# Part of the second norm's work on the keys is issued in the next part of the kernel: a retention and transformer layer on eight cores

## The diff under test

The steps of the second norm are split by their work: 65% is spread over the steps of the output product as before, and 35% over the pieces of the query part. After each piece, VectorE issues its norm operation behind the square of that piece, and ScalarE issues the matching one behind the copy of that piece, where it waits for VectorE's. The order of the norm's steps is unchanged, so the slots' 16 remain in the output product.

```diff
+NORM_Q = 0.35
...
@@ act_s3
-        while k < len(todo):
+        while k < share[N]:
             self.act_norm(act, k, todo[k])
             k += 1
...
     def norm_shares(self):
-        todo, N = self.norm_steps(), 4 * self.r.OT
+        todo, N, Q = self.norm_steps(), 4 * self.r.OT, H * self.r.NR
         work = [x[3] + 200 for x in todo]
         share, k, done = [0], 0, 0
-        for n in range(1, N + 1):
-            while k < len(todo) and done + work[k] <= sum(work) * n // N:
+        for n in range(1, N + Q + 1):
+            part = (1 - NORM_Q) * n / N if n <= N else 1 - NORM_Q * (N + Q - n) / Q
+            while k < len(todo) and (n == N + Q or done + work[k] <= sum(work) * part):
                 done += work[k]
                 k += 1
             share.append(k)
+        assert share[N] >= CT
         return share
...
     def act_q(self, act):
+        todo, share, N = self.norm_steps(), self.norm_shares(), 4 * r.OT
         for n in range(H * r.NR):
...
             act.wait_ge(s["fq"], c.at("fq", n))
             act.activation(b.q[:, h, c0:c0 + cw], b.ps[5 + n % 3][:, 0:cw], AF.Copy,
                            scale=float(P) ** -0.5).then_inc(s["qe"], c.up("qe", n))
+            for i in range(share[N + n], share[N + n + 1]):
+                self.act_norm(act, i, todo[i])
...
     def dve_q(self, dve):
+        todo, share, N = self.norm_steps(), self.norm_shares(), 4 * r.OT
...
             dve.tensor_tensor(b.q2[n % 3][:, 0:cw], q, q, op=ALU.mult).then_inc(s["q2"], c.up("q2", n))
+            for i in range(share[N + n], share[N + n + 1]):
+                self.dve_norm(dve, i, todo[i])
```

## The computation

```python
xn = _layernorm(x)                                  # first norm
s = _L0_attn_ref(xn, ...)                           # ends with: silu(x @ w_g) * yn @ w_proj
# transformer layer on hidden_states = xn
def transformer_layer(x, ...):
    xn = layer_norm(x, ln1_scale, ln1_bias)         # the second norm
    q = (xn @ wq.T).reshape(B, S, H, DH)            # needed for the routed tokens only ("slots")
    k = (xn @ wk.T).reshape(B, S, H, DH)            # needed for all tokens
    v = (xn @ wv.T).reshape(B, S, H, DH)
    ...
output = jnp.where(d == 0, out0, jnp.where(d == 1, out1, out2))
...
g = _silu(_L0_ffn_ref(xn, ...))
x = x + s * g
```

## The kernel as it stood

| | before |
|---|---|
| median of 3 runs | 1939.57 us (1927.78 to 1941.12) |
| profiled execution, its own time | 1937.55 us |
| its span (core 0, the slowest) | 1935.4 us |
| spans of the even cores 0, 2, 4, 6 | 1935.4, 1912.8, 1921.7, 1929.5 us |
| spans of the odd cores 1, 3, 5, 7 | 1892.1, 1889.0, 1887.0, 1883.5 us |
| core 0, output product | 715 to 902 us |
| core 0, slots' query part | 902 to 962 us |
| PE / PEld / DVE / ACT / POOL busy, share of the span | 90 / 61 / 58 / 43 / 10% |
| mean granted TensorE clock, core 0 | 0.956 |

### One profiled run, no edit

One profiled execution on the slowest core, in us unless ns is written; L12 is line 12 of the kernel. 1 busy time (PEld: TensorE's weight loads), 2 busy tenths in 40 slices (PEclk: granted clock), 3 DMA queues, 4 the chain that ended last, 5 costly groups with the idle time before them and its releaser, 6 DMA issues.

```text
span 1935.4 us, 37786 instructions; the slowest of 8 cores (1883.5 to 1935.4 us)
## 1 busy us (share of the span) xinstructions
PE 1738.5 (90%) x15019; PEld 1189.6 (61%) x15144; DVE 1126.8 (58%) x2108; ACT 839.5 (43%) x1627; POOL 199.8 (10%) x322
## 2 busy tenths in 40 slices
PE   4799999999989989887997989887687899999995
PEld 2344556555645644334844545454487899999995
DVE  6489788788845327665335767576769250504145
ACT  4300134333442227665415767677778504040342
POOL 0000000000010110000100000100010111111145
PEclk9899999999989999998998999998698899999997
DMA  9895633544323577989906040604183799999995
GB/s 255 249 240 127 170 99 99 122 124 99 79 44 62 120 208 159 187 181 167 165 3 96 12 77 12 127 16 68 32 175 77 124 180 169 167 170 170 169 203 85
DMA packets 75834, 246.14 MB, mean 127 GB/s; under 512 B 11149, under 2 KB 20365, under 8 KB 70146
## 3 DMA queue, kind: packets, MB, share of 16 engines
q0 software_dynamic: 45552, 155.71, 47.4%
q1 hardware_dynamic: 29524, 87.06, 14.9%
q10 hardware_dynamic: 576, 0.86, 0.1%
HBM read 361.85 MB, written 36.70 MB: 206 GB/s over the span
## 4 chain that ended last, share of the span: by engine, by line
PE 44%; DMA 12%; DVE 5%; ACT 4%; issue 3%; SPq 0%; POOL 0%; ACTq 0%; DVEq 0%; POOLq 0%
PE ps L2261 20%; PE ps L1792 7%; DMA out_own<-a_xp 5%; PE ps L1086 5%; PE ps L1788 4%; DMA a_xp<-x_all 3%; PE ps L1698 3%; DMA a_ring<-wu 2%; ACT a_pb L1972 2%; PE ps L2092 2%; DVE a_ta L2195 1%; DMA a_xr<-xs_rows 1%; PE ps L1863 1%; PE ps L1510 1%; PE ps L1889 1%
## 5 line engine op out<-in xcount | busy, mean ns | idle before, releaser
L1086 PE MATMUL ps<-a_xn,a_ring 128*128 128x512 bf16 (+1 forms) x2255 | 442.2, 345 | 4.4 <-issue 2.0
L1086 PEld LDWEIGHTS ps<-a_xn,a_ring 128*128 128x128 bf16 x2304 | 222.3, 98 | 170.2 <-issue 7.5
L2381 POOL DMA_DIRECT2D a_ring<-wu x276 | 146.6, 536 | 1654.6 <-PE ps L1086 398.5
L2326 DVE TENSOR_TENSOR a_x<-ps,a_x 128x384 f32<-128x384 f32 (+1 forms) x192 | 115.3, 602 | 267.9 <-PE ps L2261 267.9
L1972 ACT ACTIVATE a_pb<-ps,a_bz 128x384 bf16<-128x384 f32 (+1 forms) x336 | 189.3, 595 | 115.8 <-PE ps L1868 67.5
L2261 PE MATMUL ps<-a_x2n,a_ring 128*128 128x0 bf16 x3072 | 213.8, 234 | 12.7 <-ACT a_x2n L2146 9.4
L2261 PEld LDWEIGHTS ps<-a_x2n,a_ring 128*128 128x128 bf16 x3072 | 210.9, 100 | 15.2 <-ACT a_x2n L2146 11.7
L2294 ACT ACTIVATE a_h<-ps 128x384 bf16<-128x384 f32 (+1 forms) x192 | 100.8, 525 | 247.8 <-PE ps L2261 247.8
L2261 PE MATMUL ps<-a_h,a_ring 128*128 128x0 bf16 x3072 | 207.6, 230 | 0.0
L2261 PEld LDWEIGHTS ps<-a_h,a_ring 128*128 128x128 bf16 x3072 | 204.8, 98 | 0.0
L1792 PE MATMUL ps<-a_ring,a_xn 128*128 128x512 bf16 x622 | 158.8, 388 | 17.1 <-DMA a_ring<-wu 16.0
(11 more groups left out here) (198 smaller groups left out, 2374.8 us busy)
## 6 DMA issues: line engine op xcount, KB each, us to landing
a_ring<-wu POOLq DMA_DIRECT2D x276, 512.0 KB, 14.5
a_xb<-x_all SPq DMA_DIRECT2D x20, 1024.0 KB, 15.7
a_tab<-tabf SPq DMA_DIRECT2D x16, 1280.0 KB, 7.5
a_xp<-x_all SPq DMA_DIRECT2D x40, 256.0 KB, 6.8
out_own<-a_xp SPq DMA_DIRECT2D x40, 256.0 KB, 8.2
xn_rows<-a_xt SPq DMA_DIRECT2D x10, 512.0 KB, 19.4
xs_rows<-a_xs SPq DMA_DIRECT2D x4, 1280.0 KB, 12.0
s_rows<-a_so SPq DMA_DIRECT2D x40, 128.0 KB, 6.5
```

The costliest lines, as they stand in the source:

```text
L1086: i = pe.matmul(ps[:, 0:cw], wt[:, ct * P:(ct + 1) * P], b.xn[:, ct, r.L * P + c0:r.L * P + c0 + cw], start=(ct == 0), stop=(ct == CT - 1))
L2326: dve.tensor_tensor(x2, b.ps[n % 6][:, 0:cw], x2, op=ALU.add).then_inc(s["f2e"], c.up("f2e", n))
L2381: pool.dma_start(out=b.ring[slot][:], in_=w_in).then_inc(s[w], c.up(w, key, 16))
```

## A guess before measuring

Even cores set the time: transfers bound the output product, ScalarE's serial hand-over the changed query part. +17 us there and -4 us back give +13, rounded down a little to 1951 us, range 1938 to 1966 us.

## Measured

New time over old: 1.0099, so slower.

Before, the kernel took 1937.39 us (median of 6 runs, 1927.78 to 1941.12), with the change 1955.76 us. The ratio is 1.0099, with a 95% interval from 1.0062 to 1.0136: the change makes the kernel slower by about 18 us. One of the 6 runs with the change took 2007.03 us at a lower granted clock on cores 0 to 3 (0.93 to 0.96), and the ratio leaves it out. In the profiled execution the even cores span 1943.4, 1953.3, 1949.5 and 1932.6 us; their mean is 1944.7 us against 1924.9 us before. The odd cores still end first, at 1908 to 1921 us.

What follows compares the result with a forecast made beforehand.

Steps and rivals of the forecast that it cites:

- room by busy time: Query part: ScalarE would go from 25 to about 45 us busy, yet its serial hand-over with VectorE would set the pace.
- this sum: ScalarE's query part: 17 wide steps at 2.25, 16 narrow at 1.8, 15 pieces without at 0.45: 74 us against TensorE's 54.
- below TensorE's time nothing is paid for the hand-over: Query part with half of the share: ScalarE 49 us under TensorE's 54, stage 62-70 us, ratio 0.998 to 1.004.
- the banks' slack: Query part: three banks hide only the first delays, so with 74 against 54 us the stage grows by about 17 us.
- the 4 us that were to come back: Output product and the norm's tail before the first query pieces: 3 to 6 us come back, taken as 4.
- The 9 us: Output product: the norm on ScalarE, 6% of the chain of waits, holds about 9 us over the whole stage.
- The stronger way: Output product: norm delays gate and copies more than the chain shows; 20 us or more come back, kernel near 1936 us.
- The clock: TensorE: idle time may give back some clock, so rounded down a little; a lower clock in new gaps would lengthen it.
- nothing later absorbs it: After the query part: nothing waits for ScalarE or for weights so that it could absorb the growth of about 17 us.

## Review

### Why the prediction was right in direction and size class, and where its terms missed

**The main cause.** The kernel became slower by about 18 us (1937.39 to 1955.76 us) because in the slots' query part each moved norm step puts a wait of ScalarE for VectorE in the middle of ScalarE's copies: copy, square, scale, bias, and only then the next copy. The query part of the even cores grew from 64.4 to 84.1 us. With the same work in the same stage, but the bias step issued two pieces later so that it finds its scale step done, it took 65.3 us, and the kernel 0.9988 times the time of before (0.9962 to 1.0013). The loss belongs to the order of issue, not to the work: 18.8 of the 19.7 us go with it, and the rest is within what cores differ by.

**Right: room by busy time isn't room.** The prediction held that ScalarE, with about 45 of 60 us busy, would still pace the stage. In the trace after, ScalarE is busy 47 of 82 us and waits 34 of them for VectorE. The prediction gave a piece with a wide step (512 columns) 2.25 us, one with a narrow step (256) 1.8 us and one without a step 0.45 us. On core 0, the 17 rounds from one wide scale step to the next take 43.5 us for 30 pieces, where this sum gives 44.1; the first 15 narrow ones take 27.2 us for 17 pieces, where it gives 27.9. A wide step alone takes 2.19 or 2.36 us, a narrow one 1.70 to 1.88.

**Right: below TensorE's time nothing is paid for the hand-over.** The same sum gives 49 us for ScalarE with half of the share, under TensorE's 54. With half of the share the query part grew by 3.6 us instead of 19.7, and the kernel's time was that of before (0.9990, 0.9958 to 1.0022). The waits spread over the stage were gone: on core 0 TensorE was busy in all of the 46 us from 910 to 956 us. Of the 3.6 us, 2.3 are a longer wait at the start of the stage, for VectorE to finish the output product, and its cause is open.

**Missed: the banks' slack was taken off, and the growth was 20 us.** From 74 against 54 us the prediction made 17, since three banks would hide the first delays. Measured are 19.7 us. From the first to the last piece's last matmul the even cores took 60.4 us before and 76.4 us after, 16.0 more; both figures lie above the 54 and the 74, as each holds a wait of 6 to 7 us at the start for VectorE to finish the output product. The other 3.7 us lie behind the last piece: what the banks hide while TensorE runs ahead comes back there, since the keys' part waits for the last copy and the last norm step. ScalarE and VectorE are about three pieces behind when TensorE ends, so the keys' part starts 7.5 to 8.0 us after the last matmul of a piece starts, where it was 3.9 to 4.5 us before.

**Named wrong: where TensorE waits.** The prediction spoke of the three banks. The matmul that adds up the squares of piece n - 2 stands in TensorE's queue behind piece n, and it waits for VectorE's square, which comes after the copy that frees the bank. In the mean of the even cores TensorE waits 20.7 us at this matmul, where it was 6.9 us before. The sum of a round doesn't change by this. The Trainium skill ("PSUM — Partial Sum Buffer", section "Engine vs sequencer instructions") says that matmuls start and complete in program order and that the queues of ScalarE and VectorE are strict first in, first out. The trace agrees where it was read: at 910.86 us TensorE's next piece started only behind the squares' matmul that had waited 0.52 us, and at 909.77 us ScalarE's copy of a finished piece only behind the bias step that had waited 1.09 us.

**Missed: the 4 us that were to come back.** Most of it was to come from the output product, as a third of about 9 us that the norm on ScalarE would hold there, the rest from the norm's tail before the first query pieces. The 9 us don't follow from the row: 6.2% of the chain that was read, 76 us long, are 4.7 us, and 6.2% of the whole stage would be 11.6. Neither part is seen. The output product took 183.9 us on average over the three kernels that hold the same two thirds of the norm there, against 184.6 us before, and cores of one kernel differ by 13 to 16 us. TensorE's wait at the start of the query part was 6.9, 6.5 and 4.4 us in these kernels, 6.1 us before. The norm's 6% on the chain of waits was read as time that would be freed; but the next thing on that chain is a transfer that is late anyway. With the norm of all tokens left out, ScalarE did about 31 us less work, its wait for `x` on core 0 grew from 67.7 to 80.3 us, and the stage was 3.4 us shorter. With half of the bytes of `x` neither loaded nor stored from the eighth tile on, and all of the norm in place, it was 24 us shorter. The stronger way that the prediction named, 20 us or more given back, is out: with the moved third left out and put nowhere, the kernel took 1.0005 times the time of before (0.9968 to 1.0041). Whether up to 4 us do come back isn't settled by these runs.

**The clock.** The prediction rounded down for a clock that idle time might give back, and named a lower clock in the new gaps as a risk. Core 0's granted clock was 0.66 from 901 to 906 us, after the wait at the start of the stage, but 1.00 from 912 to 966 us, with the new gaps in it, and 0.959 over the whole span against 0.956 before. So neither moved the time by much on this core.

**Right: nothing later absorbs it.** From the first matmul of the keys' part to the end the even cores took 962.3 us before and 961.8 us after. The odd cores' query part, which was to grow by about as much, grew more, from 54.9 to 80.1 us in the mean, as 31 of their 32 pieces carry a wide step. They still ended first: the slowest of them 43 us before the slowest even core before the change, and 33 us after.

**The sum.** Forecast were +17 - 4 = +13 us and 1951 us; measured are +20 and about 0 in the two stages on the traces, and +18 us and 1955.76 us in the times. Both misses point the same way, and the range of 1938 to 1966 us held them.

### What to carry to other kernels

Before work is moved to where engines look idle, write down one round of the stage as a chain: who waits for whom within it, and how long the round gets. If an engine must wait in the middle of its queue for a partner that itself waits for it, the durations add up, however little each engine is busy; issue the dependent half a round or two later, and the same work fits. And an operation that stands on the chain of waits between late transfers is not time that its removal frees: look first at what the engine would wait for next.

### What the runs showed of the hardware

The share of busy time misled in the query part. The Trainium skill ("Perfetto Trace Analysis", section "Identifying the Most-Contended Engine") advises to take the most occupied engine first, and for ScalarE and VectorE calls occupancy a fair measure of how near they are to their limit. Here the measurement decides otherwise: in the changed query part the most occupied engine was TensorE with 61.45 of 82.00 us, while ScalarE (57% busy, 46.95 us) and VectorE (54%) set the pace together.

ScalarE's bias step took 0.705 us for 512 columns (median, in the kernel before). The Trainium skill ("ScalarE: Activation LUTs", section "What ACT_TABLE_LOAD costs") gives about 280 ns plus 0.833 ns for each column with a bias operand, which is an estimate of 0.707 us by that page, and the trace agrees.

TensorE's clock fell to its lower level after an idle stretch. With the change, but the bias step issued two pieces later, core 0's TensorE was idle for 7.3 us at the start of the query part, while VectorE was still busy with the output product. Busy time by stage, granted clock third from the end:

```profile
892.00:896.00 4.00, 4.00 (x53) 3.52 (x52) 0.75 (x1) 1.83 (x3) 2.12 (x4) 1.00 0.84 185
896.00:904.00 8.00, 0.67 (x6) 0.56 (x5) 6.96 (x14) 5.88 (x13) 0.53 (x1) 0.69 1.02 140
904.00:909.00 5.00, 5.00 (x42) 4.98 (x41) 2.60 (x6) 2.25 (x4) 0.00 (x0) 0.50 1.04 205
909.00:915.00 6.00, 6.00 (x90) 6.00 (x89) 2.83 (x6) 3.94 (x9) 1.05 (x2) 0.98 1.04 178
```

The clock was at 0.50, the 1.2 GHz level, from 904 to 909 us, then at 2.4 GHz again: 42 matmuls in 5 us, then 90 in 6. In the changed kernel the granted clock also fell after the 4.9 us wait at the start of the query part, to 0.66 on average from 901 to 906 us. The short gaps that follow did not do this: from 912 to 966 us its granted clock on core 0 was 1.00, with TensorE busy 45.9 of 54 us.
